# A linear-attention decoder layer: small norm operations dropped, output squares by halves, two weight splits moved to the next round

**Profiler page.** One profiled execution on the slowest core, in us unless ns is written; L12 is line 12 of the kernel. 1 busy time (PEld: TensorE's weight loads), 2 busy tenths in 40 slices (PEclk: granted clock), 3 DMA queues, 4 the chain that ended last, 5 costly groups with the idle time before them and its releaser, 6 DMA issues. The chain is left out here.

```text
span 3237.1 us, 77313 instructions
## 1 busy us (share of the span) xinstructions
PE 2968.4 (92%) x28560; PEld 2453.4 (76%) x28560; DVE 2725.0 (84%) x6397; ACT 1873.6 (58%) x5939; POOL 613.7 (19%) x925
## 2 busy tenths in 40 slices
PE   1799999999999999999999999999999999748999
PEld 0678888888888888888888888888888888525665
DVE  5588888889888989888988888988888888689984
ACT  3465666565666666666665666666566656433332
POOL 0121212121111212121211121212121211063220
PEclk7799999999999999999999999999999999859999
DMA  5433323333323333323233333333332333020000
GB/s 216 136 99 92 106 80 93 93 106 91 105 86 106 85 106 93 105 78 94 87 93 104 92 104 90 100 90 106 93 106 77 97 91 86 11 95 20 23 17 17
DMA packets 400489, 288.31 MB, mean 89 GB/s; under 512 B 230354, under 2 KB 361554, under 8 KB 382164
## 3 DMA queue, kind: packets, MB, share of 16 engines
q1 hardware_dynamic: 400116, 283.36, 28.9%
HBM read 232.58 MB, written 50.73 MB: 88 GB/s over the span
## 5 line engine op out<-in xcount | busy, mean ns | idle before, releaser
L995 DVE SCALAR_TENSOR_TENSOR conv<-xb,convw,conv 128x512 f32<-128x512 f32 x768 | 594.6, 778 | 81.0 <-ACT conv L707 63.9
L505 PE MATMUL bank<-x_hi,w_hi 128*128 128x512 f32 x1024 | 428.0, 418 | 13.6 <-DMA x_lo<-x_lo_scratch 12.6
L505 PE MATMUL bank<-x_hi,w_lo 128*128 128x512 f32 x1024 | 401.9, 392 | 0.0
L505 PE MATMUL bank<-x_lo,w_hi 128*128 128x512 f32 x1024 | 400.5, 391 | 0.0
L701 ACT ACTIVATE xb<-bank 128x512 f32<-128x512 f32 x256 | 161.3, 630 | 312.3 <-PE bank L505 287.8
L517 PE MATMUL bank<-w_hi,x_hi 128*128 128x256 f32 x1024 | 304.9, 298 | 23.3 <-ACT conv L707 23.3
L517 PE MATMUL bank<-w_lo,x_hi 128*128 128x256 f32 x1024 | 289.6, 283 | 0.0
L517 PE MATMUL bank<-w_hi,x_lo 128*128 128x256 f32 x1024 | 289.5, 283 | 0.0
L1057 POOL TENSOR_TENSOR small<-small,half 128x4 f32<-128x4 f32 x64 | 64.6, 1009 | 1104.5 <-DVE small L823 1104.5
L1085 POOL COPY halo<-xb 128x12 f32<-128x12 f32 x256 | 69.6, 272 | 937.4 <-ACT xb L701 937.2
L505 PEld LDWEIGHTS bank<-x_hi,w_hi 128*128 128x128 f32 x1024 | 193.8, 189 | 50.6 <-DMA x_lo<-x_lo_scratch 12.8
(11 more groups left out here) (238 smaller groups left out, 7751.6 us busy)
## 6 DMA issues: line engine op xcount, KB each, us to landing
x_hi<-x_hi_scratch SPq DMA_DIRECT2D x64, 1024.0 KB, 5.0
x_lo<-x_lo_scratch SPq DMA_DIRECT2D x64, 1024.0 KB, 8.2
E<-decay_scratch SPq DMA_DIRECT2D x64, 512.0 KB, 5.6
M_scratch<-M SPq DMA_DIRECT2D x128, 256.0 KB, 2.3
w_raw<-in_w_proj SPq DMA_DIRECT2D x64, 384.0 KB, 8.5
w_raw<-in_w_out SPq DMA_DIRECT2D x32, 256.0 KB, 7.4
Tc<-T_scratch SPq DMA_DIRECT2D x64, 128.0 KB, 2.4
xT<-in_x_chunks SPq DMA_DIRECT2D x1, 4096.0 KB, 12.5
```

The lines of the kernel that those rows point to most:

```text
L505: mm = pe.matmul(banks[j % 2][:].rearrange("p (b t) -> p b t", b=B), lhsT=t[f"w_{p}"][:, k, j, :], rhs=t[f"x_{q}"][:, k], start=i == 0, st ...
L995: dve.scalar_tensor_tensor(out=y3, in0=xb[:, :, i:i + C], scalar=t["convw"][:, j, i:i + 1], in1=y3, op0=ALU.mult, op1=ALU.add).then_inc(on ...
```

**Starting point.**

| | before |
|---|---|
| time, median of 3 (lowest to highest) | 3256.14 us (3249.07 to 3257.91) |
| the profiled execution's own time; its span | 3238.95 us; 3237.1 us |
| TensorE: busy, share of the span | 2968.4 us, 92% |
| VectorE: busy | 2725.0 us, 84% |
| ScalarE: busy | 1873.6 us, 58% |
| GpSimd: busy | 613.7 us, 19% |
| granted TensorE clock, mean | 0.968 of full |

**Computes.**

```python
mixed = silu(causal_conv4(hidden @ w_qkv));  z = hidden @ w_z
q, k, v = split(mixed);  q = l2norm(q) / sqrt(128);  k = l2norm(k)
beta = sigmoid(hidden @ w_b);  g = -exp(A_log) * softplus(hidden @ w_a + dt_bias)
def step(Sm, (q_, k_, v_, g_, b_)):          # scan over the 512 tokens
    Sm = Sm * exp(g_)
    delta = (v_ - k_ @ Sm) * b_
    Sm = Sm + outer(k_, delta)
    return Sm, q_ @ Sm
og = o * silu(z)
on = og * rsqrt(mean(og * og) + 1e-6) * norm_w
attention = on.reshape(B, S, 4096) @ w_out
```

**Change tried.**

- VectorE no longer copies the last column of the decay (`last`), the cumulative decay (`cum`), its negative (`ncum`) or r2/128 (`wq`) into small columns. The setup stores the cumulative decay already negated, and the users read it, E and r2 directly. The output sum becomes a subtraction; the output factors carry 128 in their epsilon instead.
- ScalarE squares the output (`lengths`) in two halves, each behind its own semaphore count.
- On VectorE, the first tap of the fourth convolution and the sum of Tc (`y_part(r + 1, 0)`) move ahead of the first low part of the output (`turn(r, 0)`).
- The splits of the gate weights (parts 4 and 5) move from the end of round r to the middle of the round after it, on ScalarE and GpSimd alike.

The diff, without the lists of names and buffer sizes:

```diff
@@ -194,8 +194,10 @@
             act.wait_ge(on["tokens"], h + 1)
-            act.activation(t["tok"][:, 2 * h:2 * h + 2, :, :].rearrange("p b c n -> p (b c n)"), banks[4 + h][:],
-                           ACT.Copy).then_inc(on["tok_copied"], 1)
+            for k, sign in ((0, -1.0), (1, 1.0)):
+                act.activation(t["tok"][:, 2 * h:2 * h + 2, :, k * HV:(k + 1) * HV].rearrange("p b c n -> p (b c) n"),
+                               banks[4 + h][:].rearrange("p (m n) -> p m n", n=2 * HV)[:, :, k * HV:(k + 1) * HV], ACT.Copy,
+                               scale=sign).then_inc(on["tok_copied"], 1)
 
@@ -268,8 +270,8 @@
     n2, r2, nk = (lambda s: of(s, 0)), (lambda s: of(s, 8)), (lambda s: of(s, 16, 4))
-    cf, cum, ncum, wq, last = (lambda s: of(s, 24)), (lambda s: of(s, 32)), (lambda s: of(s, 40)), (lambda s: of(s, 48)), (lambda s: of(s, 56))
-    cfl = lambda s: of(s, 64)
+    cf, cfl = (lambda s: of(s, 24)), (lambda s: of(s, 32))
+    ncum = lambda s, b, j: tok[:, b, s % NC, 0, s // NC, j:j + 1]
     two = lambda name, s: t[f"{name}{s % 2}"]
@@ -623,11 +625,11 @@
                 act.wait_ge(on["QS"], 2 * later(s) + half + 1)
-                act.wait_ge(on["cum"], s + 1)
                 act.wait_ge(on["on"], 2 * s)
...
                     u = 4 * half + i
-                    op = act.activation(O[:, u // HJ, u % HJ], banks[6 + half][:, i * C:(i + 1) * C], ACT.Copy, scale=cum(s)[:, u:u + 1])
+                    op = act.activation(O[:, u // HJ, u % HJ], banks[6 + half][:, i * C:(i + 1) * C], ACT.Copy,
+                                        scale=ncum(s, u // HJ, u % HJ))
                 op.then_inc(on["O_state"], 1)
@@ -637,7 +639,7 @@
                     act.wait_ge(on["SD"], 2 * grown(s))
-                    act.wait_ge(on["ss"], s)
+                    act.wait_ge(on["ss"], 2 * s)
                 for i in range(4):
@@ -661,13 +663,14 @@
         def lengths(s):
-            act.wait_ge(on["og"], 2 * s + 2)
             act.wait_ge(on["SD"], 2 * grown(s + 1))
...
                 act.wait_ge(on["f"], 4 * (s - 1) + 1)
-            for u in range(8):
-                op = act.activation(De[:, u // HJ, u % HJ], O[:, u // HJ, u % HJ], ACT.Square, accum_out=t["ss"][:, u:u + 1])
-            op.then_inc(on["ss"], 1)
+            for half in range(2):
+                act.wait_ge(on["og"], 2 * s + half + 1)
+                for u in range(4 * half, 4 * half + 4):
+                    op = act.activation(De[:, u // HJ, u % HJ], O[:, u // HJ, u % HJ], ACT.Square, accum_out=t["ss"][:, u:u + 1])
+                op.then_inc(on["ss"], 1)
 
@@ -757,6 +760,8 @@
                 silu(r + 2, 0)
+                split(r + 2, 4)
+                split(r + 2, 5)
             if fresh:
@@ -781,8 +786,6 @@
                 split(r + 3, 3)
-                split(r + 3, 4)
-                split(r + 3, 5)
             if solve:
@@ -796,9 +799,6 @@
                                        t["eye4"][:].rearrange("p b s -> p (b s)"), 0.0, ALU.mult, ALU.add).then_inc(on["E"], 1)
-            for j in range(HJ):
-                dve.wait_ge(on["E"], 2 * s + j + 1)
-                dve.tensor_copy(by2(last(s))[:, :, j], t["E"][:, j, :, C - 1]).then_inc(on["last"], 1)
 
@@ -806,12 +806,11 @@
                 dve.wait_ge(on["Vn"], 2 * s + 2)
-                dve.wait_ge(on["ncum"], s + 1)
                 dve.wait_ge(on["on_turned"], 2 * s)
...
                     op = dve.scalar_tensor_tensor(out=R[:, u // HJ, u % HJ], in0=banks[4 + half][:, i * C:(i + 1) * C],
-                                                  scalar=ncum(s)[:, u:u + 1], in1=two("Vn", s)[:, u // HJ, u % HJ], op0=ALU.mult, op1=ALU.add)
+                                                  scalar=ncum(s, u // HJ, u % HJ), in1=two("Vn", s)[:, u // HJ, u % HJ], op0=ALU.mult, op1=ALU.add)
                 op.then_inc(on["R"], 1)
@@ -823,21 +822,16 @@
             dve.reciprocal(r2(s), n2(s)).then_inc(on["r2"], 1)
-            dve.tensor_copy(by2(cum(s)), tok[:, :, c, 0, h]).then_inc(on["cum"], 1)
             dve.wait_ge(on["r2"], s + 1)
...
             dve.wait_ge(on["cf"], s + 1)
-            dve.wait_ge(on["last"], 2 * s + 2)
-            dve.tensor_tensor(cfl(s), cf(s), last(s), ALU.mult).then_inc(on["cfl"], 1)
-            dve.wait_ge(on["cum"], s + 1)
-            dve.tensor_scalar(ncum(s), cum(s), -1.0, None, ALU.mult).then_inc(on["ncum"], 1)
-            dve.tensor_scalar(by2(wq(s)), r2(s)[:, 4:8].unsqueeze(2).broadcast_to([128, B, HJ]), 1.0 / DH, None, ALU.mult).then_inc(on["wq"], 1)
+            dve.wait_ge(on["E"], 2 * s + 2)
+            dve.tensor_tensor(by2(cfl(s)), by2(cf(s)), t["E"][:, :, :, C - 1].rearrange("p j b -> p b j"), ALU.mult).then_inc(on["cfl"], 1)
             for half in range(2):
...
                     dve.wait_ge(on["cf"], s + 1)
-                    dve.wait_ge(on["E"], 2 * s + 2)
                     if s:
@@ -943,7 +937,7 @@
                     dve.wait_ge(on["O_state"], 2 * later(s) + half + 1)
-                    dve.tensor_tensor(o2, bank[:], o2, ALU.add).then_inc(on["O_sum"], 1)
+                    dve.tensor_tensor(o2, bank[:], o2, ALU.subtract).then_inc(on["O_sum"], 1)
                     dve.wait_ge(on["O_sum"], 2 * later(s) + half + 1)
@@ -967,18 +961,18 @@
         def factors(s):
-            f = t["f"]
-            dve.wait_ge(on["ss"], s + 1)
-            dve.wait_ge(on["wq"], s + 1)
+            f, r2q = t["f"], r2(s)[:, 4:8].unsqueeze(2).broadcast_to([128, B, HJ])
+            dve.wait_ge(on["ss"], 2 * s + 2)
+            dve.wait_ge(on["r2"], s + 1)
             if s:
                 dve.wait_ge(on["ron"], s)
-            dve.tensor_tensor(f[:], t["ss"][:], wq(s), ALU.mult).then_inc(on["f"], 1)
+            dve.tensor_tensor(by2(f[:]), by2(t["ss"][:]), r2q, ALU.mult).then_inc(on["f"], 1)
             dve.wait_ge(on["f"], 4 * s + 1)
-            dve.tensor_scalar(f[:], f[:], 1.0 / DH, EPS_NORM, ALU.mult, ALU.add).then_inc(on["f"], 1)
+            dve.tensor_scalar(f[:], f[:], 1.0 / DH, EPS_NORM * DH, ALU.mult, ALU.add).then_inc(on["f"], 1)
             dve.wait_ge(on["f"], 4 * s + 2)
...
             dve.wait_ge(on["f"], 4 * s + 3)
-            dve.tensor_tensor(f[:], f[:], wq(s), ALU.mult).then_inc(on["f"], 1)
+            dve.tensor_tensor(by2(f[:]), by2(f[:]), r2q, ALU.mult).then_inc(on["f"], 1)
 
@@ -1027,10 +1021,13 @@
                 x_part(r + 1, 0)
+            if ahead:
+                taps(r + 2, 3, (0,))
+            if solve:
+                y_part(r + 1, 0)
             if state:
...
             if solve:
-                y_part(r + 1, 0)
                 turn_T(r + 1, 1)
@@ -1040,7 +1037,7 @@
             if ahead:
-                taps(r + 2, 3)
+                taps(r + 2, 3, (1, 2))
             if state:
@@ -1112,8 +1111,8 @@
             if fresh:
-                for j in range(2, 6):
-                    split(r + 3, j)
+                split(r + 3, 2)
+                split(r + 3, 3)
```

More of the change, by code:

```diff
@@ L38 @@
     w_hi w_lo proj halo xb y save tap silu z z_read
-    E last kq_turned K_read squares n2 r2 nk cum cf cfl ncum wq gram M P v_turned Vn
+    E kq_turned K_read squares n2 r2 nk cf cfl gram M P v_turned Vn
     base Tc Uc X Xc Y T64 Y4_read XF xf UF U_done
@@ L92, in decoder_kernel @@
                                  ("w_raw", KT, 6, 128), ("E", HJ, B, C),
-                                 ("M", B, HJ, C), ("P0", B, HJ, C), ("P1", B, HJ, C), ("sums", 8), ("small0", 72),
-                                 ("small1", 72), ("K0", B, DH), ("K1", B, DH), ("Vn0", B, HJ, DH), ("Vn1", B, HJ, DH),
+                                 ("M", B, HJ, C), ("P0", B, HJ, C), ("P1", B, HJ, C), ("sums", 8), ("small0", 40),
+                                 ("small1", 40), ("K0", B, DH), ("K1", B, DH), ("Vn0", B, HJ, DH), ("Vn1", B, HJ, DH),
                                  ("ends0", HJ, B), ("ends1", HJ, B),
```

**Outcome.** Run time went down by 2.5%.

The changed kernel takes 3169.57 us (median of 4, 3164.02 to 3176.67) against 3252.61 us: ratio 0.9748 (95% interval 0.9718 to 0.9777), by the ratio 82 us faster. The forecast was 3216 us, at least 3190, so the gain is twice the forecast 40 us.

The account below looks back on a forecast made before the run. TensorE, busy 92% of the span, was taken to bound the 64 attention rounds. The terms 19 + 14 + 17 + 5 - 15 = 40 us off 3256 gave 3216 us, range 3190 to 3245.

Parts of the forecast that it names:

- That TensorE bounds the rounds and only its waits can give time: In the 64 attention rounds TensorE is busy 92% of the span; time can only come from its waits for other engines.
- The sum of Tc ahead of the low part: On VectorE, adding Tc before the output's low part removes most of TensorE's 22.3 us wait at the second X product; 19 us.
- The squares by halves: On ScalarE, squares start after the output's first half, so conv comes about 1 us earlier for the gate projection; 14 us.
- The moved weight splits: Two of three splits leave where U and T64 are late: 17 us gained; VectorE's output gating slows next round: 15 back.
- The small operations: Five VectorE operations of about 165 ns, some 53 us, off TensorE's path but advancing M and P; 5 us.
- The discounts: Gains taken below TensorE's listed waits: Tc 19 of 22.3 us, conv 14 of 23.3, U and T64 17 of 15.2 plus 8.3.
- The strongest adverse case: Moved splits stall VectorE every round (30 us), TensorE awaits low weights, recovered waits mostly reappear: about 3272 us; slower 0.05.

**Why the prediction had the direction right and the size half.**

The main cause of the measured 82 us is the new order of VectorE (one tap of the fourth convolution and the sum of Tc ahead of the first low part of the output), which fills an idle stretch with work. In the kernel before, VectorE waited 118 us in the attention rounds, 1.8 us in each, for ScalarE's high part of the output, with that tap and the sum of Tc queued behind the wait. The new order alone made the kernel 53 us faster (ratio 0.9838, 0.9809 to 0.9868; an estimated 11 us of it is a higher granted clock in its runs, 0.9695 against 0.966); the change without it is worth 31 us (0.9905). Within the intervals the two add up to the whole, 0.9748. About half of the order's part is the tap (27 us lost with the tap alone moved back, about 13 either way); the rest, some 24 us, falls to the sum of Tc.

- **That TensorE bounds the rounds and only its waits can give time:** right in the main. Waits of 69 us were named: for ScalarE's conv ahead of the gate projection, for Tc ahead of the second X product, and for U and T64, two parts of the inverted matrix; 66.9 us of them went.
- **The sum of Tc ahead of the low part, 19 us:** the mechanism was right, but this step failed by leaving out the rest of the same move: the tap that moves ahead as well was put at nothing. TensorE's listed wait for Tc (22.3 us) was taken as all that the order could give. With the order alone undone the kernel lost 51 us (about 13 either way): Tc returned (22.8 us), and the wait for R (the normed output, which TensorE turns) grew by 15 us, conv by 4 and U by 3. With only the tap moved back, 27 us were lost (ratio 0.9831 against 0.9748), although no wait of TensorE for the sum of Tc was listed; the 24 us between the two are near the wait for Tc. The reason stood on VectorE's side of the profile: VectorE idled where the tap of 0.73 us could run, and with the tap back its idle time there grew by 43 us. With the old order it gated the output 0.85 us later in the one round compared, and ScalarE's conv and R were 0.86 us later. How the tap's 27 us reach TensorE is partly open: in the profile of that kernel, whose span is 35 us longer, TensorE's listed waits account for 10 us and a lower granted clock in two stretches for an estimated 17.
- **The squares by halves, 14 us from the gate's wait for conv:** half right. With the squares in one piece the wait was 22.5 us, with halves 1.7, but the time differed by 11 us (about 13 either way, so not told from zero), and R was 11.8 us with the squares in one piece and 20.8 with halves. The other cause of that wait, a VectorE late with the output, was not seen: the new order alone took it from 23.3 to 12.1. That share does not carry over to the whole change: with the order new, the splits moved and the small operations dropped, but the squares in one piece, it was 22.5 again. Which of these raised it is not shown.
- **The moved weight splits, 17 us from U and T64, less 15 given back in the next round through Xc:** a net gain of 2 us was forecast, and undoing the move cost 18 us (about 15 either way). The step that failed is where the 15 us are paid. VectorE did lose them: its gating of the output, slowed beside GpSimd's splits, went from 76.4 to 92.1 us of busy time in all, and was 79.6 with the splits moved back. TensorE paid little of it: its wait for Xc, which VectorE writes for TensorE's next product, went from 19.4 to 20.6 us, and was 19.3 with the splits moved back. Where VectorE made up for the loss is not shown. Of the two waits, T64 was the splits' (7.7 us with the splits moved back, 9.5 with the new order alone). U had more than one cure: it was 15.2 us before, 3.4 with the new order alone, and 3.4 with the whole change but the order.
- **The small operations, 5 us:** in line. Put back, they cost 7 us (about 15 either way, so not told from zero). Their rows before add up to 48.9 us of VectorE (18.5, 9.3, 10.5 and 10.6), where the forecast reckoned with 53.
- **The discounts:** the three gains named were cut from 69 us of waits to 50 in case they reappeared. They reappeared only as 7 us at R and 1 at Xc, and a stall cost more than its row: from the four transposes ahead of the second X product to that product, the starts lie 60.3 us apart in total before and 34.3 after (63 times each), 26 us where the row for Tc said 22.3.

On the last point, the Trainium skill, "Perfetto Trace Analysis", section "Identifying the Most-Contended Engine", calls matmul busy time a poor measure of headroom because matmuls are pipelined, and names MFU (the share of the peak arithmetic rate) and the busy share of the weight loads instead. This case's trace agrees: matmul busy time fell from 2968.4 to 2953.0 us with the work unchanged, so its share of the span rose only from 92 to 93%, while the weight loads stayed at 2453.4 and 2455.8 us and their share rose from 76 to 78%. The weight loads' idle time on the three lines for conv, U and Tc fell by 68 us where the matmul waits showed 59.

The strongest adverse case, both moved splits stalling VectorE until TensorE waits for the low weights, did not come: the wait for the low weights is 1.0 us, once in the whole run.

**What to carry to other kernels.**

Read the waits of the helper engines before sizing a reorder: a long wait of an engine that runs in a fixed order, with ready work behind it, can be worth more than the one wait of the bounding engine that this work ends, as other waits behind that engine can shrink too (53 us here, where the wait for Tc was 22.3). Before dividing such waits between parts of a change, ask of each releaser what made it late: here the new order alone ended Tc and took conv from 23.3 to 12.1 us and U from 15.2 to 3.4. A wait that two parts of a change can each end must not be given to one of them. A delay moved onto a helper engine need not reach the bounding one: here 15.7 us on VectorE became 1.2 us in TensorE's wait behind it.

**What was not expected of the hardware.**

One VectorE product took over twice its time beside a GpSimd operation, and its neighbour no longer than usual. VectorE's timeline of the changed kernel, in a round with the moved splits:

```profile
1568.55 0.67 DVE L940 TENSOR_TENSOR O<-bank,O 128x512 f32<-128x512 f32 x1
1569.26 1.62 DVE L943 TENSOR_TENSOR O<-O,sz 128x512 f32<-128x512 f32 x1
1570.80 0.68 DVE L940 TENSOR_TENSOR O<-bank,O 128x512 f32<-128x512 f32 x1
1571.52 0.69 DVE L943 TENSOR_TENSOR O<-O,sz 128x512 f32<-128x512 f32 x1
```

GpSimd's timeline beside it:

```profile
1567.66 2.67 POOL L1087 TENSOR_TENSOR w_lo<-w_raw,w_hi 128x512 fp32r<-128x512 f32 x2 [1.35 <-ACT w_hi L740]
```

The product of two SBUF tensors that starts at 1569.26, inside the splits, takes 1.62 us; the next, after their end at 1570.33, takes 0.69. The sum with one input from a PSUM bank takes 0.67 and 0.68 us, the first of them inside the splits. The Trainium skill, "SBUF — State Buffer", section "Who interferes with whom", says that a VectorE instruction with two SBUF inputs contends with a GpSimd instruction that reads SBUF, and one with at most one such input outside certain modes does not. The trace agrees, 1.62 against 0.67 us.
